# Bias rows as three bf16 parts on partitions 0, 32 and 64, added by one bf16 product over 128 rows

## The diff under test

The one row of biases is loaded to 96 partitions instead of one, and the row of offsets' biases to 128. GpSimd makes three bf16 parts of it, one on each of the partition ranges 0 to 31, 32 to 63 and 64 to 95; VectorE does the same with the offsets' bias. The rows of ones become a bf16 pattern over 128 partitions that is zero except on partitions 0, 32 and 64. Each bias product is then one bf16 product over 128 partitions, into the same PSUM range as before. The bias of the last, chosen matrix stays as it was.

```diff
-    A0s.0 P.0 ... A2.0 A0s.1 A3.0.4 Sl.3 A0a.1 Sl.7
+    A0s.0 P.0 ... A2.0 A0s.1 B.0 A3.0.4 Sl.3 A0a.1 Sl.7
-        brow = sb("brow", [1, 5 * 128])
+        brow = sb("brow", [96, 5 * 128])
+        bpart = sb("bpart", [128, 5 * 128 + HN], BF16)
+        pattern = sb("pattern", [128, 4, 128], BF16)
-        boffr = sb("boffr", [1, HN])
-        ones_row = sb("ones_row", [1, 128])
-        valid_rows = sb("valid_rows", [1, 3, 128])
-        b_kv1 = brow[:, 0:256]
-        b_out, b_q1, b_out1 = (brow[:, i * 128:(i + 1) * 128] for i in range(2, 5))
+        boffr = sb("boffr", [128, HN])
+        b_kv1 = bpart[:, 0:256]
+        b_out, b_q1, b_out1 = (bpart[:, i * 128:(i + 1) * 128] for i in range(2, 5))
+        b_off = bpart[:, 5 * 128:]
+        all_rows, valid_rows = pattern[:, 3], [pattern[:, i] for i in range(3)]
 # SyncE's loads
-            ... (brow[:], rows)
+            ... (brow[:], rows.partition_broadcast(96))
-            sp.dma_start(boffr[:], boff).then_inc(ld_mats, 16)
+            sp.dma_start(boffr[:], boff.partition_broadcast(128)).then_inc(ld_mats, 16)
 # GpSimd, piece P
-                    step(pool.memset(ones_row[:], 1.0))
-                    step(pool.memset(valid_rows[:], 0.0))
-                    step(pool.memset(valid_rows[:, 0, 1:128], 1.0))
+                    step(pool.memset(pattern[:], 1.0))
+                    step(pool.memset(pattern[:, 0, 0:1], 0.0))
                     for two in range(2):
-                        step(pool.memset(valid_rows[:, 1 + two].rearrange("p (j k) -> p j k", j=4)[:, :, 0:KT + 1 - two], 1.0))
+                        step(pool.memset(pattern[:, 1 + two].rearrange("p (j k) -> p j k", j=4)[:, :, KT + 1 - two:32], 0.0))
+                    pool.wait_ge(ld_cst, 16)
+                    step(pool.tensor_scalar(pattern[:], pattern[:], cst[:, C_PART:C_PART + 1], None, ALU.mult))
+                    step(pool.memset(bpart[96:128, :], 0.0))
 # GpSimd, new piece
+                elif kind == "B":
+                    pool.wait_ge(ld_v, 16 * 3)
+                    step(pool.tensor_copy(bpart[0:96, 0:640], brow[:]))
+                    for r in (slice(32, 64), slice(64, 96), slice(64, 96)):
+                        step(pool.tensor_tensor(brow[r], brow[r], bpart[r, 0:640], ALU.subtract))
+                        step(pool.tensor_copy(bpart[r, 0:640], brow[r]))
+                    pool.nop().then_inc(bpart_ready, 1)
 # TensorE: rows_out (A5b, G0b, G0c, G3b), T, Y
-                pe.matmul(MISC[:, 0:width], ones_row[:], bias, start=True, stop=False)
+                pe.matmul(MISC[:, 0:width], all_rows, bias, start=True, stop=False)
-                    pe.wait_ge(ld_v, 16 * 3)
+                    pe.wait_ge(bpart_ready, 1)
-                    pe.matmul(MISC[0:1, 128:128 + HN], bq1, WoffT,
+                    pe.matmul(MISC[:, 128:128 + HN], bq1.broadcast_to((128, 128)), WoffT,
-                    rows_out(m, QpT[:], Woff2[:], boffr[:], HN)
+                    rows_out(m, QpT[:], Woff2[:], b_off, HN)
 # VectorE, piece Y
-                    step(dve.tensor_tensor(boffr[:], boffr[:], cst[0:1, C_REF:C_REF + HN], ALU.add))
+                    step(dve.tensor_tensor(boffr[:], boffr[:], cst[:, C_REF:C_REF + HN], ALU.add))
                     dve.wait_ge(misc_ready, m + 1)
+                    dve.wait_ge(pre_pool, 3)
                     dve.tensor_copy(Woff2[:], MISC[:, 0:HN])
-                    step(dve.tensor_tensor(boffr[:], MISC[0:1, 128:128 + HN], boffr[:], ALU.add))
+                    step(dve.tensor_tensor(boffr[:], MISC[:, 128:128 + HN], boffr[:], ALU.add))
+                    dve.nop().then_inc(misc_free, 1)
+                    step(dve.tensor_copy(b_off[0:96], boffr[0:96]))
+                    for r in (slice(32, 64), slice(64, 96)):
+                        dve.tensor_tensor(boffr[r], boffr[r], b_off[r], ALU.subtract).then_inc(dve_done, 1)
+                        done[0] += 1
+                    dve.wait_ge(dve_done, done[0])
+                    dve.tensor_copy(b_off[32:64], boffr[32:64])
+                    step(dve.tensor_copy(b_off[64:96], boffr[64:96]))
+                    step(dve.tensor_tensor(boffr[64:96], boffr[64:96], b_off[64:96], ALU.subtract))
+                    step(dve.tensor_copy(b_off[64:96], boffr[64:96]))
                     dve.nop().then_inc(off_ready, 1)
-                    dve.nop().then_inc(misc_free, 1)
```

More of the change, by code:

```diff
@@ L40 @@
 POOL_SPLITS = (5, 8)
-C_ID, C_K0, C_KR, C_LOC, C_REF, C_RANK, C_TAIL, C_VALID, C_SQ, C_SK, C_SEL, C_N = (
-    0, 128, 129, 130, 132, 212, 220, 221, 222, 223, 224, 240)
+C_ID, C_K0, C_KR, C_LOC, C_REF, C_RANK, C_TAIL, C_VALID, C_SQ, C_SK, C_SEL, C_PART, C_N = (
+    0, 128, 129, 130, 132, 212, 220, 221, 222, 223, 224, 240, 241)
 M_WO, M_WKV, M_WQT, M_WOT, M_WQ1, M_OFF, M_WR1, M_BQ1, M_N = 0, 128, 384, 512, 640, 768, 848, 880, 881
@@ L50 @@
 ORDER = """
-    A0s.0 P.0 A0a.0 K.0 A0b.0 Sh.0 W0.0 A1.0.0-1 Sh.1 A1.0.2-3 Sh.2 A1.0.4-5 A2.0 A0s.1 A3.0.4 Sl.3 A0a.1 Sl.7
+    A0s.0 P.0 A0a.0 K.0 A0b.0 Sh.0 W0.0 A1.0.0-1 Sh.1 A1.0.2-3 Sh.2 A1.0.4-5 A2.0 A0s.1 B.0 A3.0.4 Sl.3 A0a.1 Sl.7
     Sl.0-1 Sl.6 Sl.4 A3.0.0 A0b.1 A3.0.1-2 V.0 Y.0 A3.0.3 A1.1.0-1 A4.0 A1.1.2-3 A4t.0 A1.1.4 Sl.8 A1.1.5 Sl.2
@@ L237, in build @@
         ld_w2 = [sem(f"ld_w2_{i}") for i in range(NE // 3)]
-        (dve_done, act_done, pool_done, pre_pool, pre_dve, gate_ready, lg_ready, noise_ready, k4_ready, k_ready, bqkl_ready, nhk_ready, nhq_ready,
+        (dve_done, act_done, pool_done, pre_pool, pre_dve, gate_ready, lg_ready, noise_ready, k4_ready, k_ready, bqkl_ready, bpart_ready, nhk_ready, nhq_ready,
          cr_ready, v_ready, v_read, off_ready, mask_ready, keymask_ready, tab_ready, chosen_ready, chosenT_ready, wsel_ready, misc_ready, misc_free, var_ready, rstd_ready, xn_ready, nmt_ready, q4_ready,
@@ L244, in build @@
             sem(n) for n in (
-                "dve_done act_done pool_done pre_pool pre_dve gate_ready lg_ready noise_ready k4_ready k_ready bqkl_ready nhk_ready nhq_ready "
+                "dve_done act_done pool_done pre_pool pre_dve gate_ready lg_ready noise_ready k4_ready k_ready bqkl_ready bpart_ready nhk_ready nhq_ready "
                 "cr_ready v_ready v_read off_ready mask_ready keymask_ready tab_ready chosen_ready chosenT_ready wsel_ready misc_ready misc_free var_ready rstd_ready xn_ready nmt_ready q4_ready "
@@ L285, in _ @@
                 sp.dma_start(dst, src).then_inc(ld_small, 16)
-            for dst, src in ((Wv[:], wv), (bv_rows[:], bv.partition_broadcast(128)), (brow[:], rows)):
+            for dst, src in ((Wv[:], wv), (bv_rows[:], bv.partition_broadcast(128)), (brow[:], rows.partition_broadcast(96))):
                 sp.dma_start(dst, src).then_inc(ld_v, 16)
@@ L588, in _ @@
                         if ch == 0:
-                            valid, rws = (valid_rows[:, 0], ones_row[:])[two], ctxP[:, two:two + R0]
+                            valid, rws = (valid_rows[0], all_rows)[two], ctxP[:, two:two + R0]
                         else:
-                            valid, rws = valid_rows[:, 1 + two], ctxR[:, two].rearrange("p s k -> p (s k)")
+                            valid, rws = valid_rows[1 + two], ctxR[:, two].rearrange("p s k -> p (s k)")
                         pe.matmul(o, valid, b_kv1, start=True, stop=False)
@@ L1104 @@
     consts[:, C_SK] = np.where(row % 32 // DK == 2, -1.0, 0.0)
+    consts[:, C_PART] = (row % 32 == 0) & (row < 96)
     consts[:, C_SEL:C_SEL + H] = (row[:, None] % H == np.arange(H)) & (row[:, None] < NPART * H)
```

## What the kernel has to compute

```python
x = x + tanh(g_xattn[0]) * L0_xattn(layernorm(x), ctx, mask, ...)      # ... @ Wo + bo
x = x + tanh(g_ffn[0]) * L0_ffn(layernorm(x), ...)                     # 8 routed experts and a shared one
x = x + tanh(g_xattn[1]) * L1_xattn(ctx, ctx, layernorm(x), ...)
x = x + tanh(g_ffn[1]) * (layernorm(x) @ W[idx] + b[idx])
# in L1_xattn
K = einsum('bmd,ed->bme', k, Wk) + bk
V = einsum('bmd,ed->bme', v, Wv) + bv
Qp = einsum('bqd,ed->bqe', q, Wq) + bq
off = einsum('bqd,ed->bqe', Qp, Woff) + boff        # positions that are then gathered from K and V
out = einsum('bqd,ed->bqe', ctx, Wo) + bo
```

## The kernel as it stood

| | before |
|---|---|
| time, median of 3 runs | 149.43 us |
| the profiled execution's own time | 149.99 us |
| its span on the slowest core (core 6) | 148.2 us |
| spans of the cores | 142.1 to 148.2 us |
| PE busy, share of the span | 104.8 us, 71% |
| DVE (VectorE) busy | 90.5 us, 61% |
| ACT (ScalarE) busy | 57.5 us, 39% |
| POOL (GpSimd) busy | 27.4 us, 19% |
| 72 to 97 us: PE busy, granted clock | 20.94 us of 25, 0.99 |
| 110 to 128 us: DVE busy, PE busy, granted clock | 14.11 us, 8.62 us of 18, 0.59 |
| 128 to 148.2 us: DVE busy, PE busy, granted clock | 10.54 us, 8.56 us of 20.2, 0.58 |
| positions of tile 1: from issue to landing of the narrow table (OHR) | 8.35 us, to 118.5 us |
| last step of piece Y on DVE (80 columns), then the next DVE step (nmax) | 0.22 us at 31.03, nmax at 31.49 |

### Its profile

The page is one execution under the profiler, slowest core; times in us unless marked ns, Lnnn a source line. Parts: engine busy times, 40 slices in busy tenths (PEclk is TensorE's granted clock), DMA queues, the critical chain, the costliest instruction groups (busy, mean ns, idle before and its releaser), DMA issues.

```text
span 148.2 us, 3130 instructions; the slowest of 8 cores (142.1 to 148.2 us)
## 1 busy us (share of the span) xinstructions
PE 104.8 (71%) x1185; PEld 82.1 (55%) x1185; DVE 90.5 (61%) x285; ACT 57.5 (39%) x150; POOL 27.4 (19%) x44
## 2 busy tenths in 40 slices
PE   6642939998499989999997999349282075961423
PEld 2331418775267779899975698347081074850312
DVE  3437889678512533576775143785988299969430
ACT  3075973612043577656935372102225012140000
POOL 7580049400104101310100000020029000010010
PEclk9995595699755999999999999955568555586555
DMA  4899899900000000000000099920039970000000
GB/s 130 155 162 369 279 277 243 244 7 0 4 0 0 7 0 0 4 0 4 2 0 0 11 151 244 401 93 4 0 96 216 301 285 4 7 0 18 0 0 18
DMA packets 11815, 13.84 MB, mean 93 GB/s; under 512 B 1927, under 2 KB 8728, under 8 KB 11801
## 3 DMA queue, kind: packets, MB, share of 16 engines
q1 hardware_dynamic: 11385, 13.26, 33.1%
q10 hardware_dynamic: 416, 0.39, 0.9%
HBM read 13.44 MB, written 0.21 MB: 92 GB/s over the span
## 4 chain that ended last, share of the span: by engine, by line
PE 36%; issue 27%; DVE 18%; DMA 10%; ACT 2%; POOL 2%; SPq 2%; POOLq 0%; DVEq 0%; ACTq 0%
PE DOWN L720 6%; DMA OHR<-scratch_positions 6%; PE UP L710 5%; DMA Wk<-in_wk 3%; PE RING L640 2%; PE RING L643 2%; PE RING L645 2%; POOL rstd L340 2%; PE RING L622 2%; DVE OHM L1041 2%; PE MISC L550 2%; DVE nmax L940 2%; PE SUM L665 2%; PE RING L625 1%; PE SUM L668 1%
## 5 line engine op out<-in xcount | busy, mean ns | idle before, releaser
L485 ACT ACTIVATE hT<-UP,b1c 128x128 f32<-128x128 f32 x72 | 20.2, 372 | 8.6 <-PE UP L710 8.3
L340 POOL TENSOR_TENSOR rstd<-ve,mhalf 128x1 f32<-128x1 f32 x8 | 5.3, 657 | 84.4 <-DVE ve L782 84.4
L720 PE MATMUL DOWN<-W,hT 128*128 128x128 f32 x144 | 19.0, 280 | 0.0
L747 PE MATMUL RING<-TAB,OHM 128*128 128x32 f16 x320 | 10.3, 187 | 10.2 <-issue 8.6
L720 PEld LDWEIGHTS DOWN<-W,hT 128*128 128x128 f32 x144 | 17.1, 192 | 0.6 <-issue 0.2
L747 PEld LDWEIGHTS RING<-TAB,OHM 128*128 128x128 f16 x320 | 10.2, 105 | 11.3 <-issue 8.9
L503 ACT ACTIVATE GV<-RING 128x256 f32<-128x256 f32 x10 | 6.3, 626 | 24.0 <-PE RING L750 24.0
L710 PE MATMUL UP<-xnTf,W 128*128 128x128 f16 x216 | 14.5, 219 | 0.0
L710 PEld LDWEIGHTS UP<-xnTf,W 128*128 128x128 f16 x216 | 13.0, 98 | 0.7 <-issue 0.2
L451 ACT ACTIVATE PT<-RING 128x512 f32<-128x512 f32 x10 | 6.0, 598 | 8.2 <-PE RING L645 6.5
L750 PE MATMUL RING<-TAB,OHR 128*128 128x128 f16 x80 | 9.1, 285 | 0.0
(11 more groups left out here) (227 smaller groups left out, 217.3 us busy)
## 6 DMA issues: line engine op xcount, KB each, us to landing
OHM<-scratch_positions SPq DMA_DIRECT2D x10, 512.0 KB, 10.2
w1f<-in_w SPq DMA_DIRECT2D x3, 768.0 KB, 8.3
W<-in_w SPq DMA_DIRECT2D x3, 768.0 KB, 11.2
OHR<-scratch_positions SPq DMA_DIRECT2D x8, 160.0 KB, 7.3
W<-in_w SPq DMA_DIRECT2D x1, 512.0 KB
M<-in_mats SPq DMA_DIRECT2D x1, 440.5 KB
Wq<-in_wq ACTq DMA_DIRECT2D x1, 256.0 KB, 4.4
Wk<-in_wk SPq DMA_DIRECT2D x1, 256.0 KB, 4.7
```

Of the source, the lines that this page charges most:

```text
L340: pool.tensor_tensor(rstd[:, b], ve[:, b], mhalf[:], ALU.pow).then_inc(rstd_ready, 1)
L485: last = act.activation(hT[:, i % HSLOTS, chunk], UP[:, i % 2, chunk], ACT.Silu, scale=1.0 / W1SCALE, bias=b1c[:, piece[2] * NC + c:piece[ ...
L720: last = pe.matmul(o, hT[:, i % HSLOTS, c * T:(c + 1) * T], W2[:, e, c, :], start=(c == 0), stop=(c == NC - 1))
L747: pe.matmul(o[:, h], OHM[:, b, n, h], TAB[:, 0, part, h, :], start=((h, part) == (0, 0)), stop=False)
```

## Timing with the edit

Run time went up by 1.7%.

The changed kernel takes 152.41 us (median of 4 runs, 151.25 to 153.59) against 149.6 us for the kernel before in the same session: a ratio of 1.0173, with an interval of 1.0112 to 1.0234. It is slower by 1.7%; the forecast was 147.7 us.

The account below looks back on a forecast made before the run. Where the bias products act, TensorE, the positions' round trip and successive MISC steps were taken to bound the kernel in turn. Savings of 2.3 us less 0.7 us added gave a 1.6 us gain: 147.7 us, range 146.0 to 149.4 us.

Parts of the forecast that it names:

- a gain of 2.3 us on TensorE: Bias products on the path: 0.6 us, about 0.8 us, 0.4 us and 0.5 us saved, counted as 2.3 us.
- a cost of 0.7 us: All added work: GpSimd's new piece, VectorE's narrow steps in Y and the larger loads together lose 0.7 us.
- What bf16 products save: Each bias product: about 0.3 us shorter early, 0.5 us in the table pieces, 0.4 to 0.5 us late.
- the products of tile 0's offsets and of the first half of the K and V table: Ahead of tile 0's positions: 1.25 us saved on TensorE, about 0.8 us left after VectorE's position steps.
- the one of tile 1's offsets: Bias product of tile 1's offsets, counted on the path with 0.4 us saved.
- The second attention's last output product: Last output product's bias, counted on the path with 0.5 us saved.
- The bias product of the first tile's output projection: First output projection's bias product: saving covered by the positions' DMA or by VectorE, so not counted on the path.
- How long GpSimd needs: GpSimd's new piece: seven steps of 640 columns, 10 to 12 us, ending near 33 us; weight halves end about 39 us.
- What GpSimd's work costs others: New piece ends ahead of first use at 36.4 us; next norm needs GpSimd about 39 us: 0 to 1 us lost.
- The forecast's way to the slow side: GpSimd, slowed beside busy VectorE, needs 15 us, holds A5b.0 and next norm 3 us: 150.2 us; slower chance 0.11.
- What the narrow steps in Y cost: VectorE in Y, ahead of row maxima: five or six steps of 0.2 us, about 0.5 us reaching first attention's end.

## Review

### Why the prediction was wrong

The prediction was 147.7 us, a gain of 2.3 us on TensorE less a cost of 0.7 us. Measured were 152.41 us against 149.6 us. The forecast's own sum gives 147.8 us from 149.43 us. The main cause is the time in which VectorE and GpSimd run side by side, between 22 and 41 us: the split of the biases keeps GpSimd busy there until 38.7 us instead of 27.7 us on the slowest core, its steps hold VectorE's, and VectorE carries the path, so the first attention's context came at 41.4 us instead of 35.3 us (means over the cores). Of these 6.1 us, 2.0 us had been lost when piece Y began (the VectorE steps that add up and, new, split the offsets' bias), and 4.1 us are its length, 4.75 us instead of 0.64 us: about 1.8 us for the added steps by themselves and 2.3 us for GpSimd's work beside them. With six of GpSimd's split steps left out, and nothing changed on VectorE, the kernel took 147.88 us, and VectorE's seven added steps took 1.65 us instead of 4.1 us.

**What bf16 products save: right in kind, too small.** The prediction counted about 0.3 us early, 0.5 us in the table pieces and 0.4 to 0.5 us late for each product, 2.3 us of them on the path. Measured from the context of tile 0 to the end, the kernel is 3.8 us faster (103.6 against 107.4 us, means over the cores). The 256-column product went from 0.63 to 0.11 us. Start to start, the products of tile 0's offsets and of the first half of the K and V table, each with its bias, took 1.37 us instead of 3.04 us (1.67 us saved, where 1.25 us was counted), and the one of tile 1's offsets 0.56 us instead of 1.15 us (0.6 us, where 0.4 us was counted). For a late product of 128 columns the prediction had taken the 0.64 us of one of 80 columns; the last one took 0.72 us before and 0.08 us after.

The largest piece that was missed lies between the last norms of the two tiles: 10.9 us instead of 12.7 us. The second attention's last output product, which was counted with 0.5 us, is in it with 0.7 us. The bias product of the first tile's output projection, called covered by VectorE, is in it too: it stands in TensorE's list ahead of the last two gathers of tile 1, and the pair of products took 0.54 us instead of 1.31 us to the next gather on core 6. VectorE did wait there. Timeline of DVE, core 6, its first product behind that pair, the kernel before and then the kernel after:

```profile
130.80 0.42 DVE L1051 TENSOR_TENSOR prod<-RING,Qx 128x256 f32<-128x256 f32 x1 [1.14 <-ACT GV L503]
```

```profile
132.71 0.42 DVE L1073 TENSOR_TENSOR prod<-RING,Qx 128x256 f32<-128x256 f32 x1
```

The wait of 1.14 us for the gathered rows is gone; in the mean of the eight cores it fell from 1.0 to 0.1 us. Together with the 0.7 us that is 1.6 of the 1.8 us. No run shortened one of these products alone.

**How long GpSimd needs: the ends right, in part by luck.** The prediction gave 10 to 12 us, ending near 33 us, and the weight halves ending about at 39 us. Its own rows, 1.49 and 1.32 us for 512 columns, come to 11.5 to 13 us for seven steps of 640 columns. The piece took 9.3 us, which is less than either, and began at 23.6 us, 2 us later than the place in the kernel before; so it ended at 32.9 us, and the weight halves at 38.7 us. The next norm did not wait for it: GpSimd idled 7.25 us before it.

**What GpSimd's work costs others: the step that failed.** The prediction asked only whether somebody waits for GpSimd's result, and let 0 to 1 us be lost. Nobody waited for it, and it still cost. Beside it, five weight halves on VectorE (the splits of the experts' first weights) took 6.5 us instead of 4.46 us. With VectorE's added split steps left out and GpSimd's kept, piece Y still started at 33.3 us instead of 31.3 us, and with both left out at 32.5 us, so 0.8 us of that is GpSimd's six steps. Most of the cost came in Y itself, whose seven added steps took 1.65 us with a quiet GpSimd and 4.1 us beside it. The forecast's way to the slow side had GpSimd slowed by VectorE. That happened too, but not enough to matter: a GpSimd cast on 32 partitions took 1.06 us beside the weight halves and 0.73 us behind them. What cost time was VectorE held by GpSimd. The Trainium skill's page "SBUF — State Buffer", section "Who interferes with whom", says that VectorE and GpSimd share one pair of ports to SBUF, that the one that comes first keeps it for its whole instruction, and that a VectorE instruction with two SBUF inputs beside a GpSimd instruction that reads SBUF, or a copy or cast in a two-port mode, is blocked meanwhile, while a reduction is not. The trace agrees for many steps and not for all. A difference of 32x80 that takes 0.23 us alone took 1.12 us and ended 0.09 us behind GpSimd's instruction, a cast that takes 0.19 us took 1.04 us and ended 0.06 us behind, all 32 weight halves that began inside a GpSimd difference or cast ended 0.55 us behind it, and the row maxima kept their time (1.19 us for two, as before). But inside a GpSimd TENSOR_SCALAR a sum with two SBUF inputs kept its 0.24 us on seven of eight cores, and a cast of 32x80 its 0.19 us on six; there the measurement decides.

**What the narrow steps in Y cost: mis-sized.** The prediction had five or six steps of 0.2 us, of which 0.5 us reach the end of the first attention. There are seven, 1.65 us by themselves, and they took 4.1 us on the slowest core while GpSimd's displaced weight halves ran beside them; with GpSimd done before Y they took 1.65 us. As the row maxima stood behind them on VectorE, and TensorE's next products behind the maxima, hardly any of it was hidden: with six of them left out the context came 3.2 us earlier and the kernel took 148.09 us.

**The two costs are not a sum.** At the context GpSimd's parts alone cost about 1.7 us, VectorE's alone 1.4 us, and both 4.9 us. Y alone grew by 2.3 us beyond the sum. TensorE's clock is part of it as well: it idled while VectorE was in Y, and its granted clock around the context was 0.64 in the mean, against 1.00 in the kernel before and with either GpSimd's steps or both sets left out; what that cost by itself is seen only behind the context, where the first output product came 0.2 us slower. With both sets left out the kernel took 146.93 us, 0.9807 of the kernel before: the bf16 products, less the first copies and the wider loads that stayed in, are worth about 3 us, and making the second and third parts cost more than that. With everything kept and VectorE's split moved to a stretch in which GpSimd is idle, the kernel took 149.6 us, no different from the kernel before (0.9987, 0.9936 to 1.0038), as the steps there held up the last expert sums of the first tile by about 1.4 us instead, and another 1.0 us was lost ahead of them that is not explained.

What stays open: about 1.2 us at the context that remained with both sets of steps left out. The wider loads were not tried by themselves.

### What to carry to other kernels

Work that is put on an idle GpSimd can be paid for by VectorE where VectorE runs SBUF-to-SBUF steps beside it, as here; before placing it, look at what VectorE does in that stretch and whether the path runs over VectorE, not only at when the result is needed. A piece that goes ahead of other work on an engine moves that work as well: here it pushed GpSimd's weight halves beside steps that had been alone. And a new chain of narrow steps belongs where its engine really waits; that another engine is the busy one does not make the slot free.

### What the runs showed of the hardware that was not expected

- One difference of 32x80 elements on VectorE took 0.23 us with a quiet GpSimd and 1.12 and 0.56 us beside its weight halves; a cast of 32x80 took 0.19 us and up to 1.04 us. The longest of them end 0.06 to 0.1 us after a GpSimd instruction, and a weight half of 128x512 0.55 us after it, on every core: these are held until GpSimd's instruction is over and not slowed in proportion. The 0.56 us is not explained by that.
- It is not every step, and GpSimd's operation has a part in it. A sum of 128x80 with both inputs in SBUF (below, core 6 of the kernel after) kept 0.24 us in the middle of a GpSimd TENSOR_SCALAR that the trace shows from 33.11 to 34.64 us, on seven of eight cores, and 22 of the 31 weight halves that began inside a TENSOR_SCALAR in the kernel before kept 0.68 us. But the cast of 32x80 at 36.79 us was held to the end of a TENSOR_SCALAR (0.61 us). GpSimd's spans are rough, so where exactly it lets go is open.

```profile
33.81 0.24 DVE L896 TENSOR_TENSOR boffr<-boffr,cst 128x80 f32<-128x80 f32 x1
```

- On core 6 GpSimd took 1.72 to 1.85 us for a difference on 32 partitions and 640 columns, and 1.16 to 1.32 us for one on 128 partitions and 512 columns. A cast of 640 columns took 0.71 us on 96 partitions and, behind the weight halves, 0.73 us on 32: fewer partitions saved nothing.
